# A Flamingo block on one core: constants, sends and name arithmetic of the last expert layer's routing are rearranged

**Profiler page.** How to read it: one execution, slowest core, us unless ns; L and a number is a source line. 1 busy time by engine, 2 the same in 40 slices (tenths; PEclk the granted TensorE clock), 3 DMA queues, 4 the chain that set the end, 5 groups by cost and what they waited for, 6 DMA issues and landing times. The chain is left out here.

```text
span 2511.8 us, 53191 instructions
## 1 busy us (share of the span) xinstructions
PE 2184.3 (87%) x17577; PEld 1571.3 (63%) x17578; DVE 1585.6 (63%) x4080; ACT 1389.9 (55%) x2454; POOL 1294.0 (52%) x2184
## 2 busy tenths in 40 slices
PE   1888886999999999989899999999846999999990
PEld 1454454655566655555566666766626999999990
DVE  4788776843555787777776777786636444444445
ACT  3688874455556877766677777776620222222222
POOL 5555424477665553332333337888631565556563
PEclk7899998899999999999999999999875999999995
DMA  6877727336467765555465536555336322222224
GB/s 185 220 191 188 183 73 178 85 98 156 126 159 189 185 174 126 126 123 122 113 143 123 123 87 156 134 134 147 89 136 183 100 38 34 38 37 34 38 37 141
DMA packets 235170, 311.02 MB, mean 124 GB/s; under 512 B 38335, under 2 KB 171353, under 8 KB 228699
## 3 DMA queue, kind: packets, MB, share of 16 engines
q1 hardware_dynamic: 205578, 259.17, 41.3%
q0 software_dynamic: 22864, 36.66, 7.2%
q10 hardware_dynamic: 6528, 12.58, 1.4%
HBM read 206.67 MB, written 102.56 MB: 123 GB/s over the span
## 5 line engine op out<-in xcount | busy, mean ns | idle before, releaser
L1186 ACT ACTIVATE ex<-t_ps 128x512 f32<-128x512 f32 (+1 forms) x1280 | 684.8, 579 | 201.3 <-PE t_ps L1092 152.8
L1502 DVE TENSOR_REDUCE mx<-s_ps 128x2 f32<-128x512 f32 (+1 forms) x1024 | 659.1, 684 | 187.1 <-PE s_ps L1063 114.7
L1092 PE MATMUL t_ps<-qs,ks 123*128 123x256 bf16 x2048 | 364.0, 282 | 23.7 <-ACT ex L1186 12.8
L1115 PE MATMUL pv_ps<-ex,va 128*17 128x256 f32 (+1 forms) x5120 | 325.2, 381 | 0.8 <-POOL ex L1256 0.5
L1893 PEld LDWEIGHTS x_up_ps<-x_rows_t,x_wnow 128*128 128x128 f32 x2272 | 265.9, 193 | 5.3 <-issue 0.9
L1180 ACT ACTIVATE qs<-tr_ps 27x2048 bf16<-27x2048 bf16 x128 | 239.2, 1869 | 53.2 <-PE tr_ps L1076 50.1
L1092 PEld LDWEIGHTS t_ps<-qs,ks 123*128 123x128 bf16 x2048 | 175.5, 100 | 149.0 <-ACT ex L1186 73.1
L1893 PE MATMUL x_up_ps<-x_rows_t,x_wnow 128*128 128x128 f32 x2272 | 266.5, 276 | 1.1 <-DVE x_pre L1956 0.7
L1903 PE MATMUL x_y_ps<-wdn,x_act 128*128 x1136 | 257.1, 380 | 1.2 <-DVE x_y L1967 1.2
L1923 ACT ACTIVATE x_rows_t<-x_rt_ps 128x256 f32<-128x256 f32 x72 | 27.6, 383 | 397.7 <-PE x_rt_ps L1882 397.7
L1069 PE MATMUL s_ps<-ks,qs 99*128 99x256 bf16 (+1 forms) x1024 | 190.6, 289 | 55.1 <-DVE mx L1502 42.5
(11 more groups left out here) (322 smaller groups left out, 4069.3 us busy)
## 6 DMA issues: line engine op xcount, KB each, us to landing
q_parts<-pq SPq DMA_DIRECT2D x128, 192.0 KB
qs<-q_parts SPq DMA_DIRECT2D x64, 384.0 KB, 5.0
qs<-q_parts SPq DMA_DIRECT2D x192, 128.0 KB, 5.9
k_parts<-pk SPq DMA_DIRECT2D x96, 192.0 KB
ks<-k_parts SPq DMA_DIRECT2D x96, 192.0 KB
ks<-k_parts SPq DMA_DIRECT2D x288, 64.0 KB
ks<-ctx_k_parts SPq DMA_DIRECT2D x64, 192.0 KB
ks<-ctx_k_parts SPq DMA_DIRECT2D x192, 64.0 KB
```

Source lines behind the costliest of these rows:

```text
L1092: last = pe.matmul(dst[:, t * T:(t + 1) * T], key[0:ROWS, h, t * P:(t + 1) * P], qs[q_at][0:ROWS, h, :], start=True, stop=True)
L1115: last = pe.matmul(pv_ps[i * VS:i * VS + VW, q0:T], val[:, t, k * QH + i, :], e, start=r == 0 and t == 0, stop=r == srcs - 1 and t == NT - ...
L1186: act.activation(ex[:, n % EXPS, 0:w], t_ps[n % 2][:, 0:w], ACT.Exp).then_inc(t_read, 1)
L1502: dve.tensor_reduce(dst, s_ps[n % S_BANKS][:, :].rearrange("p (a b) -> p a b", a=dst.shape[-1]), AX.X, ALU.max).then_inc(s_read, 1)
```

**Starting point.**

| | before |
|---|---|
| median of 3 runs | 2505.54 us (2502.87 to 2514.96) |
| profiled execution, its own time | 2513.7 us |
| its span | 2511.8 us |
| mean granted TensorE clock | 0.939 |
| TensorE busy | 2184.3 us (87%) |
| VectorE busy | 1585.6 us (63%) |
| ScalarE busy | 1389.9 us (55%) |
| GpSimd busy | 1294.0 us (52%) |

**Task.**

```python
# x (16, 256, 256); D, F, E, K = 256, 1024, 8, 2
x = x + tanh(g_xattn[0]) * L0_xattn(ctx_2048, layernorm(x), b, itok)
x = x + tanh(g_ffn[0])   * L0_ffn(layernorm(x), ...)
x = x + tanh(g_xattn[1]) * L1_xattn(layernorm(x), ctx_2048, ...)
x = x + tanh(g_ffn[1])   * L1_ffn(layernorm(x), ...)

def L1_ffn(x, ...):                              # the last layer
    h = layernorm(x + causal_attention(x), g1, b1)
    probs = softmax(h @ wg)                      # (16, 256, 8)
    topv, topi = top_k(probs, 2)
    topv = topv / topv.sum(-1, keepdims=True)
    w = (topv[..., None] * one_hot(topi, E)).sum(-2)
    h1 = gelu(einsum('bsd,edf->ebsf', h, w1) + bb1)
    y = einsum('ebsf,efd->ebsd', h1, w2) + bb2
    moe = einsum('ebsd,bse->bsd', y, w)
    return layernorm(h + moe, g2, b2)
```

**Change tried.** Five tensors of constants that the attention phase makes with the same contents (`first`, `ones`, `before_me`, `tile_f`, `lane_f`) are kept for `route`, and its first block, which made them anew, is gone. ScalarE computes the exponential before it sends the up weights. The up biases come as 64 rows of 128 elements and are transposed by TensorE, where they came element by element. A pair's name, up to 8192, was one f32 number in the one-hot of its tile; now it is two bf16 numbers, the partition plus one (`lane_1`) and a code of tile and choice, multiplied in by ScalarE and GpSimd; the one-hots are bf16, one matmul gives both parts, and VectorE puts the name together.

```diff
         logits = keep.enter_context(nc.sbuf_tensor("gate_logits", [P, TILES, E], F32))
+        first = keep.enter_context(nc.sbuf_tensor("first", [P, NT, E], F32))
+        ones = keep.enter_context(nc.sbuf_tensor("ones", [P, P], F32))
+        before_me = keep.enter_context(nc.sbuf_tensor("before_me", [P, P], F32))
+        tile_f = keep.enter_context(nc.sbuf_tensor("tile_f", [P, COLS], F32))
+        lane_f = keep.enter_context(nc.sbuf_tensor("lane_f", [P, P], F32))
         attention_phase(nc, locals())
...
         own_head = sb("own_head", [P, H], BF16)
-        first = sb("first", [P, NT, E])
+        first, ones, before_me, tile_f, lane_f = (a[n] for n in ("first", "ones", "before_me", "tile_f", "lane_f"))
...
         which_f = sb("which_f", [3 * E, 1]); part_is = sb("part_is", [3 * E, 3]); tile_is = sb("tile_is", [3 * E, COLS], BF16)
-        ones = sb("ones", [P, P]); before_me = sb("before_me", [P, P])
-        tile_f = sb("tile_f", [P, COLS]); lane_f = sb("lane_f", [P, P]); name_f = ring("name_f", TOPK, [P, TILES])
+        name_f = ring("name_f", TOPK, [P, TILES])
         expert_of = sb("first_expert_of", [P, COLS], I32); row_of = sb("first_row_of", [P, COLS], I32); dest_of = sb("first_dest_of", [P, COLS], U32)
...
         z1 = [sb(f"r_z1_{k}", [P, TILES]) for k in range(4)]
-        ones = sb("r_ones", [P, P]); before = sb("r_before", [P, P])
-        first = sb("r_first", [P, E]); tile_i = sb("r_tile_i", [P, COLS], I32); tile_f = sb("r_tile_f", [P, COLS])
+        first, ones, before, tile_f, lane_f = a["first"][:, 0, :], a["ones"], a["before_me"], a["tile_f"], a["lane_f"]
+        bup_rows = sb("r_bup_rows", [E * FC, P])
         past = sb("r_past", [P, COLS, E]); ended = sb("r_ended", [P, COLS])
...
-        lane_i = sb("r_lane_i", [P, P], I32); lane_f = sb("r_lane_f", [P, P])
-        name_i = sb("r_name_i", [P, TILES], I32); name = [sb(f"r_name{j}", [P, TILES]) for j in range(TOPK)]
-        slot_i = sb("r_slot_i", [P, TILES], I32); tile_at = sb("r_tile_at", [P, TILES]); row_at = sb("r_row_at", [P, TILES])
+        lane_b = sb("r_lane_b", [P, P], BF16); tile_b = sb("r_tile_b", [P, COLS], BF16); lane_1 = sb("r_lane_1", [P, 1])
+        code_i = sb("r_code_i", [P, TILES], I32); code = [sb(f"r_code{j}", [P, TILES]) for j in range(TOPK)]
+        slot_i = sb("r_slot_i", [P, TILES], I32); tile_at = sb("r_tile_at", [P, TILES], BF16); row_at = sb("r_row_at", [P, TILES], BF16)
         CHUNK = 8
         PARTS = TILES // CHUNK
-        row_hot = [sb(f"r_row_hot{k}", [P, CHUNK, P]) for k in two]; tile_hot = [sb(f"r_tile_hot{k}", [P, CHUNK, COLS]) for k in two]
-        named = sb("r_named", [P, COLS]); dest = sb("r_dest", [P, COLS]); spare_i = sb("r_spare_i", [P, 1], I32); spare_row = sb("r_spare_row", [P, 1])
-        rank_ps, count_ps, name_ps = ps("r_rank_ps"), ps("r_count_ps"), ps("r_name_ps")
-        consts, step, passed, first_ready = sem("r_consts"), sem("r_step"), sem("r_passed"), sem("r_first_ready")
+        row_hot = [sb(f"r_row_hot{k}", [P, CHUNK, P], BF16) for k in two]; tile_hot = [sb(f"r_tile_hot{k}", [P, CHUNK, COLS], BF16) for k in two]
+        parts_at = [sb(f"r_parts_at{k}", [P, CHUNK, 2, COLS], BF16) for k in two]
+        named = sb("r_named", [P, 2, COLS]); code_at = sb("r_code_at", [P, COLS], I32); group = sb("r_group", [P, COLS]); dest = sb("r_dest", [P, COLS]); spare_i = sb("r_spare_i", [P, 1], I32); spare_row = sb("r_spare_row", [P, 1])
+        rank_ps, count_ps, name_ps, bup_ps = ps("r_rank_ps"), ps("r_count_ps"), ps("r_name_ps"), ps("r_bup_ps")
+        consts, step, bup_loaded, bup_turned = sem("r_consts"), sem("r_step"), sem("r_bup_loaded"), sem("r_bup_turned")
         shares_ready = sem("r_shares_ready")
-        hot_ready, ranked, slots_hot, slots_named, lg_ready, lg_exp = (
-            sem(f"r_{n}") for n in ("hot_ready", "ranked", "slots_hot", "slots_named", "lg_ready", "lg_exp"))
+        hot_ready, ranked, rows_hot, tiles_hot, lanes_put, codes_put, slots_named, lg_ready, lg_exp = (
+            sem(f"r_{n}") for n in ("hot_ready", "ranked", "rows_hot", "tiles_hot", "lanes_put", "codes_put", "slots_named", "lg_ready", "lg_exp"))
...
             @block.gpsimd
             def _(pool):
-                pool.memset(ones[:, :], 1.0).then_inc(consts, 1)
-                pool.memset(before[:, :], 1.0).then_inc(consts, 1)
-                pool.iota(tile_i[:, :], pattern=[[1, COLS]], base=0, channel_multiplier=0).then_inc(consts, 1)
-                pool.iota(lane_i[:, :], pattern=[[1, P]], base=0, channel_multiplier=0).then_inc(consts, 1)
-                pool.iota(name_i[:, :].rearrange("p (b t) -> p b t", b=B), pattern=[[P * NT * TOPK, B], [TOPK, NT]], base=1,
-                          channel_multiplier=NT * TOPK).then_inc(consts, 1)
                 pool.iota(spare_i[:, :], pattern=[[1, 1]], base=B * T, channel_multiplier=1).then_inc(consts, 1)
+                pool.iota(code_i[:, :], pattern=[[TOPK, TILES]], base=0, channel_multiplier=0).then_inc(consts, 1)
+                pool.tensor_copy(lane_b[:, :], lane_f[:, :]).then_inc(consts, 1)
+                pool.tensor_copy(tile_b[:, :], tile_f[:, :]).then_inc(consts, 1)
+                pool.wait_ge(consts, 4)
+                pool.tensor_copy(spare_row[:, :], spare_i[:, :]).then_inc(consts, 1)
+                pool.tensor_copy(code[0][:, :], code_i[:, :]).then_inc(consts, 1)
                 pool.wait_ge(consts, 6)
-                pool.affine_select(out=before[:, :], in_=before[:, :], compare_op=ALU.is_ge, fill=0.0, base=-1,
-                                   pattern=[[1, P]], channel_multiplier=-1).then_inc(consts, 1)
-            @block.vector
-            def _(dve):
-                for k in range(E):
-                    last = dve.memset(first[:, k:k + 1], float(E - k))
-                last.then_inc(first_ready, 1)
-                dve.wait_ge(first_ready, 1)
-                dve.wait_ge(consts, 7)
-        with nc.Block() as block:
-            @block.gpsimd
-            def _(pool):
+                pool.tensor_scalar(lane_1[:, :], spare_row[:, :], float(1 - B * T), None, ALU.add).then_inc(consts, 1)
+                pool.tensor_scalar(code[1][:, :], code[0][:, :], 1.0, None, ALU.add).then_inc(consts, 1)
+                pool.wait_ge(consts, 8)
                 pool.wait_ge(shares_ready, 1)
                 pool.dma_start(a["share_d"].rearrange("(b p r) n -> p b (r n)", b=B, p=P), share_of[:, :, :].rearrange("p (b t) k -> p b (t k)", b=B)).then_inc(a["share_stored"], 16)
+                for k in range(TOPK * PARTS):
+                    j, part = divmod(k, PARTS)
+                    codes = code[j][:, part * CHUNK:(part + 1) * CHUNK].unsqueeze(2).broadcast_to([P, CHUNK, COLS])
+                    if k >= 2:
+                        pool.wait_ge(slots_named, k - 1)
+                    pool.wait_ge(tiles_hot, k + 1)
+                    pool.tensor_tensor(parts_at[k % 2][:, :, 1, :], tile_hot[k % 2][:, :, :], codes, ALU.mult).then_inc(codes_put, 1)
...
             @block.scalar
             def _(act):
+                act.wait_ge(lg_ready, 1)
+                act.activation(pr[:, :, :].rearrange("p a b -> p (a b)"), z8[0][:, :, :].rearrange("p a b -> p (a b)"), ACT.Exp).then_inc(lg_exp, 1)
                 for x in range(E):
...
                         act.dma_start(a["wup"][:, c, x, :], a["w_up"][x, c * P:(c + 1) * P, :]).then_inc(a["w_loaded"], 16)
-                act.wait_ge(lg_ready, 1)
-                act.activation(pr[:, :, :].rearrange("p a b -> p (a b)"), z8[0][:, :, :].rearrange("p a b -> p (a b)"), ACT.Exp).then_inc(lg_exp, 1)
+                act.wait_ge(bup_turned, 1)
+                act.activation(a["bup"][:, :, :].rearrange("p e f -> p (e f)"), bup_ps[:, 0:E * FC], ACT.Copy)
+                act.wait_ge(consts, 8)
+                for k in range(TOPK * PARTS):
+                    if k >= 2:
+                        act.wait_ge(slots_named, k - 1)
+                    act.wait_ge(tiles_hot, k + 1)
+                    act.activation(parts_at[k % 2][:, :, 0, :], tile_hot[k % 2][:, :, :], ACT.Copy, scale=lane_1[:, 0:1]).then_inc(lanes_put, 1)
...
             @block.sync
             def _(sp):
-                sp.dma_start(a["bup"][:, :, :].rearrange("p e f -> p (e f)"), a["b_up"].rearrange("e (f p) -> p (e f)", p=P),
-                             allow_slow_non_contiguous=True).then_inc(a["w_loaded"], 16)
+                sp.dma_start(bup_rows[:, :], a["b_up"].rearrange("e (f p) -> (e f) p", p=P)).then_inc(bup_loaded, 16)
                 sp.dma_start(a["bdn"][:, :, :].rearrange("p e f -> p (e f)"), a["b_down"].rearrange("e f -> (e f)").partition_broadcast(P)).then_inc(a["w_loaded"], 16)
...
             @block.tensor
             def _(pe):
+                pe.wait_ge(bup_loaded, 16)
+                pe.transpose(bup_ps[:, 0:E * FC], bup_rows[:, :], a["ident"][0:E * FC, 0:E * FC]).then_inc(bup_turned, 1)
                 pe.wait_ge(hot_ready, 1)
...
```

(35 more changed lines are left out.)

**Effect.** Change in run time: -0.29%.

| | before | after |
|---|---|---|
| median, 20 runs each | 2512.4 us (2502.87 to 2522.41) | 2505.58 us (2494.67 to 2518.67) |
| span of the profiled execution | 2511.8 us | 2498.3 us |
| copy of the last gate logits ends | 1861.18 us | 1857.07 us |
| routing ends, after the logits | 66.25 us | 50.48 us |
| first copy of expert weights begins, after the logits (the "stage") | 68.59 us | 56.66 us |

The ratio is 0.9971 (95% interval 0.9959 to 0.9983): 7.3 us faster (4.3 to 10.3), 0.29%. A gain of 15.5 us was forecast, and 2490 us where 2505.58 were measured. The 20 runs also put the kernel before at 2512.4, 6.9 us above the three-run median from which the forecast had started; that 2505.58 lies so near that earlier median of 2505.54 is chance.

The account below looks back on a forecast made before the run. Routing bounded the experts' start; shortened by 21.9 us to 1905.5, it would leave the weights, ending near 1912.5, as gate, experts 15 us earlier. Predicted: 2505.5 - 15.5 = 2490 us, range 2484 to 2497.

Parts of the forecast that it names:

- the gate: Start of the last layer's experts: routing sets it before; after the change the expert weights, ending last near 1912.5 us, set it.
- Routing's own length: VectorE's routing chain, 1863.41 to 1927.43 us: was to get 21.9 us shorter and end near 1905.5.
- the missing block: Start of routing: without the block making constants, VectorE starts about 1.9 us earlier.
- the exponential: Routing's wait for ScalarE: no longer queued behind the weight sends, 9.04 us falls to some 0.5, 8.5 off.
- the constants: Routing on VectorE: four constant casts fall away, 0.9 us off.
- decoding: Routing on VectorE: decoding two parts of a name adds 1.1 us.
- The rounds of one-hots: Routing's eight rounds and tail, 31.2 us paced by f32 matmuls: some 19.5 in bf16, 11.7 off.
- The weights' landing: Expert weights, 17.8 MB: data flow from about 1863.4 us and end near 1912.5, experts starting 15 us earlier than 1927.4.
- the forecast 348 and 385: Rates for the weights' landing: 8.4 MB at 385 GB/s (21.8 us), 9.4 MB at 348 (27 us).
- the two slices of 151 and 38 GB/s: Weight traffic before the down weights start at 1891.6 us: blamed on up biases' 8192 four-byte elements, gone with 64 rows.
- The prediction's strongest rival: Weight queues disturb each other, weights end near 1917, TensorE starts after longer idling: 9 us won, 2496.5; within 0.5%: chance 0.27.

**Why the prediction was wrong on the size of the gain and right on the gate.**

The prediction held that routing set the start of the last experts before, that it would get so short that the landing of 17.8 MB of expert weights would set it instead, and that this would come 15 us earlier, with the same gain in the whole time. It forecast 2490 us (2484 to 2497), a gain of 15.5 us; measured were 2505.58 us and a gain of 7.3 us (4.3 to 10.3). Two steps failed: the landing of the weights came 3 us later than its sum, and the whole time fell by less than the experts' start moved.

**The main cause of the measured outcome.** The experts start 11.9 us earlier, counted from the last gate logits (68.59 to 56.66 us; this stretch is called the stage below). Routing fell by 15.8 us, from 66.25 to 50.48, but SyncE, which holds the experts until the weights are there, waits for them 3.9 us beyond that. Two parts of the change moved the experts' start by 5 us or more when tried by themselves. With the exponential ahead of the sends as the only edit to the kernel before, the stage fell by 5.4 us and the whole time by 0.19% (ratio 0.9981, 0.9968 to 0.9994), where all parts together gave 0.29%. With only the biases put back to loading by element, the stage of the changed kernel grew by 5.0 us. Which of the two is worth more is not shown, as they were tried on different kernels.

**The gate: right.** After the change SyncE waits 3.9 us for the down weights when all other engines have come to the barrier; before, it waited for none. With the names put back to one f32 number each, routing ended 4.2 us later and the experts started 0.4 us later; with the constants made anew inside routing it ended 1.9 us later and they started no later. With the wait for the down weights moved ahead of the first down matmuls the stage fell from 56.66 to 52.84 us, exactly routing's end plus the 2.36 us that the handover takes.

**Routing's own length: wrong by 6 us, at no cost.** The parts that were read off a row came out: the missing block gave 1.9 us, the exponential 8.6, the constants 0.9, decoding cost 1.1. The rounds of one-hots were to take 2.0 us each, 19.5 in all; they took 2.78 and 25.7. The 2.0 us are the two one-hots undisturbed (0.77 + 1.22 us), and the prediction put nothing down for GpSimd's product beside them. These are rows of the changed kernel:

```profile
1880.15 2.06 POOL L1633 TENSOR_TENSOR r_parts_at<-r_tile_hot,r_code 128x584 bf16<-128x584 bf16 x1 [11.84 <-DVE r_tile_hot L1764]
1881.11 1.72 DVE L1764 TENSOR_TENSOR r_tile_hot<-r_tile_at,r_tile_b 128x584 bf16<-128x584 bf16 x1
...
1888.53 2.01 POOL L1633 TENSOR_TENSOR r_parts_at<-r_tile_hot,r_code 128x584 bf16<-128x584 bf16 x1 [0.77 <-DVE r_tile_hot L1764]
1889.44 1.38 DVE L1748 TENSOR_TENSOR r_z<-r_z,r_z 128x256 f32<-128x256 f32 x1
...
1901.41 1.21 DVE L1765 TENSOR_TENSOR r_row_hot<-r_row_at,r_lane_b 128x1024 bf16<-128x1024 bf16 x1
1901.63 2.01 POOL L1633 TENSOR_TENSOR r_parts_at<-r_tile_hot,r_code 128x584 bf16<-128x584 bf16 x1 [0.77 <-DVE r_tile_hot L1764]
```

VectorE's one-hot of 584 elements takes 0.77 us where GpSimd is idle and 1.72 us where it starts under a product of GpSimd; it ends 0.62 us after that product does (1882.83 and 2.21). An operation that has nothing to do with the product's tiles is held as well: the product of 256 elements at 1889.44 takes 1.38 us, and 0.42 us in the first half. GpSimd's product is not stretched by the one-hot that starts under it: the last one, at 1901.63, has none under it and takes 2.01 us too. The Trainium skill, SBUF — State Buffer, section "Who interferes with whom", has a VectorE operation of two tensors in SBUF contend with GpSimd's reads, one waiting for the other; the rows agree. VectorE's three steps before had added up to 2.76 us (1.23 + 0.76 + 0.77), with the first two rounds starting 2.62 us apart, so a round of 2.78 us means that the move to GpSimd gave nothing. The 5.5 us by which the rounds got shorter are TensorE's: VectorE's waits for it in the rounds fell from 7.9 us to 2.3, as eight bf16 matmuls take 1.13 us and a batch in f32 some 3.5 (13.93 for four batches). No kernel was run that separates the two engines; this rests on the rows.

**The weights' landing: mis-sized by 3 us.** They were to be there 51.3 us after the logits, and the experts to start 15 us earlier. The mechanism was right: with the biases loaded by element the send behind them took 29.48 us again instead of 0.57, and the stage grew by 5.0 us. That short packets are what costs fits the Trainium skill, DMA: Bandwidth & Descriptors, section "Specifications", which wants 512 bytes or more in a transfer for the full rate; here they were of four bytes. But the full rate ended at 52.9 us, 1.6 us later, and SyncE's wait ended at 54.3, another 1.4 us later. Together that is 3.0 us of the forecast 15.

The lateness goes with a fall of the rate that the prediction's sum did not have. It follows the send of the 32 KB of the tokens' shares, which GpSimd makes in the midst of routing:

```profile
1866.99 1.31 POOL L1626 DMA_DIRECT2D shares<-share_of  x1 [7.73 <-DVE share_of L1710]
```

The traffic of all queues in GB/s, counted from the start of that send:

| kernel | send starts | 4 to 5 us | 5 to 6 | 6 to 7 | 7 to 8 | 8 to 9 | 9 to 10 |
|---|---|---|---|---|---|---|---|
| the changed kernel | 1866.99 us | 395 | 345 | 144 | 130 | 266 | 331 |
| the wait for the down weights later | 1873.67 us | 389 | 332 | 76 | 26 | 234 | 356 |
| the biases by element | 1867.53 us | 385 | 279 | 57 | 29 | 107 | 303 |
| the exponential first, nothing else | 1875.50 us | 390 | 295 | 37 | 41 | 189 | 377 |

In the last two SyncE's queue had not begun with the down weights, so the two weight queues do not cause it. From 5 to 12 us after the send the changed kernel moved 1.1 MB less than at 395 GB/s, an estimate of 2.9 us for the fall; parts of it were made up by a rate above the forecast 348 and 385 elsewhere. In the kernel before it fell together with the end of the up weights, and the prediction put the two slices of 151 and 38 GB/s down to the bias elements alone. No kernel was run without that send or with it moved, so that the shares cause the fall is argued from its place in time only.

The prediction's strongest rival had the two weight queues disturb each other, the weights end near 1917 us instead of 1912.5, and only 9 us won. The measured landing is 1914.1 on that scale (1861.18 + 52.9), and TensorE did not lose by its longer idle time, as the next paragraph shows.

**From the stage to the whole time: open.** The stage fell by 11.9 us, the whole by 7.3 (4.3 to 10.3), and the forecast took the two for one; its 15.5 us also hold 0.5 us more than the 15 of its own sum. From the first copy of weights to TensorE's last matmul it takes 524.1 us before and 524.5 after. From there to the end it takes 57.9 before and 60.1 after, and 57.2 to 58.9 in the six other kernels, one execution of each. So 2.1 us went in the tail of that one profile; that they are a lasting cost is not shown. In the profiles of all kernels the logits were ready between 1857 and 1864 us, with no sign that the kept constants made them later. That the constants' new places slow the attention phase was tried: with them alone in the kernel before the ratio was 0.9996 (0.9987 to 1.0005), at most 1.3 us. In every kernel with a shorter stage the whole time fell less than the stage: with the names put back 7.0 us for 11.6, with the later wait 11.6 for 15.8, with the constants made anew 10.0 for 12.0, with the biases by element 6.3 for 7.0, with the exponential alone 4.8 for 5.4. The 11.9 us lie above the changed kernel's interval of 4.3 to 10.3, so some of the gap is real there; but each interval is about 3 us or more to either side, and where the rest goes is not settled.

**The starting point.** The forecast time began from a median of three runs, 2505.54 us; with 20 runs the kernel before has 2512.4. That puts 6.9 of the 15.6 us between 2490 and 2505.58 on the base, and the rest on the gain. The right gain of 15.5 us would have ended at 2496.9, just inside the range.

**What to carry to other kernels.**

Where two chains meet at a barrier, a gain on the longer one ends at the length of the other: read both, and read the queue's waits at the barrier, which name the one that came last. A compute instruction behind sixteen sends on the same queue waits for all of them (a wait of 9.0 us here, 0.5 in front of them), and a transfer of thousands of four-byte elements holds back what is sent after it. Wait for data in front of its first use rather than at the common barrier: that was worth another 3.8 us of the stage, more than the rewriting of the names, which was worth 0.4. What it gives the whole time is not shown (ratio to the kernel before 0.9954, 0.9937 to 0.9971, for 0.9971, 0.9959 to 0.9983). And look at what small stores are sent while large loads run.

**What the runs showed of the hardware beyond what was expected.**

- A tensor operation of VectorE that started under one of GpSimd was held by it: 0.77 us became 1.72 and 0.42 became 1.38, while GpSimd's stayed at 2.0.
- In all eight profiles the traffic of the queues fell to between 26 and 144 GB/s 6 to 8 us after GpSimd sent 32 KB of shares to memory. In two of them this coincided with the end of the up weights, and the cause was not isolated.
- While both queues loaded weights, slices of 2.6 us outside that fall moved 373 to 410 GB/s; with the down weights alone, in pieces of 1 KB, the rate was 346 to 350. The Trainium skill, DMA: Bandwidth & Descriptors, section "Specifications", sets about 358 GB/s as the limit of HBM for one core; its section "Measured (HBM→SBUF, 128 partitions, SWDGE, issued from GpSimd)" names this as the share when both cores of the domain stream. Here one core is at work, and the trace shows more.
- Sixteen sends on ScalarE's queue took 9.46 us before and 14.50 us in the changed kernel, where SyncE's queue sends its large transfers at the same time; with the biases by element, which hold SyncE's queue, they took 9.68 us again.
